# Gate, rank and gather of a top-2 expert dispatch: another order, two more PSUM banks, and unit 0's ends copied by ScalarE

**Profile.** The page is one execution under the profiler, slowest core; times in us unless marked ns, Lnnn a source line. Parts: engine busy times, 40 slices in busy tenths (PEclk is TensorE's granted clock), DMA queues, the critical chain, the costliest instruction groups (busy, mean ns, idle before and its releaser), DMA issues.

```text
span 220.1 us, 3710 instructions
## 1 busy us (share of the span) xinstructions
PE 201.6 (92%) x1312; PEld 121.0 (55%) x1314; DVE 112.9 (51%) x354; ACT 73.1 (33%) x164; POOL 41.5 (19%) x68
## 2 busy tenths in 40 slices
PE   8789997895886999999999999999999999999990
PEld 7668554584782344565565466465445355545580
DVE  0236998668646555633334235135685634235372
ACT  2113866544504043233224224233325234223200
POOL 8324310023750177000000000000000000001750
PEclk9999999998569999999999999999999999999997
DMA  5999999996226189999999999999999994020222
GB/s 191 299 414 406 421 372 420 417 368 237 74 71 162 54 289 369 426 426 400 427 439 401 428 434 411 425 428 417 424 429 407 383 402 137 21 66 18 56 58 73
DMA packets 18926, 66.57 MB, mean 303 GB/s; under 512 B 2179, under 2 KB 11169, under 8 KB 16734
## 3 DMA queue, kind: packets, MB, share of 16 engines
q1 hardware_dynamic: 17758, 64.96, 75.0%
q0 software_dynamic: 1152, 1.40, 2.2%
HBM read 60.83 MB, written 6.49 MB: 306 GB/s over the span
## 4 chain that ended last, share of the span: by engine, by line
PE 70%; DVE 9%; issue 7%; DMA 6%; POOL 3%; SPq 2%; ACT 1%; POOLq 1%; DVEq 0%
PE bank L1120 26%; PE bank L1104 8%; PE bank L1102 8%; PE bank L1110 6%; PE bank L1131 5%; DMA xp<-in_xp 4%; PE bank L1137 3%; PE bank L931 2%; POOL qk_area L414 2%; PE bank L1059 2%; PE bank L1061 1%; DMA qk_area<-results_d,sl 1%; PE bank L987 1%; DVE rsin L604 1%; PE bank L1172 1%
## 5 line engine op out<-in xcount | busy, mean ns | idle before, releaser
L1120 PE MATMUL bank<-ring,xp 128*64 128x512 f32 x272 | 63.7, 597 | 1.4 <-ACT xp L524 1.4
L1120 PEld LDWEIGHTS bank<-ring,xp 128*64 128x64 f32 x272 | 27.1, 137 | 24.4 <-issue 16.0
L712 DVE TENSOR_TENSOR xp<-bank,biases 128x512 f32<-128x512 f32 x34 | 23.4, 691 | 32.0 <-PE bank L1110 31.4
L414 POOL DMA_INDIRECT qk_area<-results_d,sl x8 | 8.1, 1007 | 117.0 <-issue 117.0
L520 ACT ACTIVATE xp<-bank 128x512 f32<-128x512 f32 x17 | 10.2, 598 | 50.0 <-PE bank L1120 50.0
L779 DVE COPY wt<-bank 128x192 f32<-128x192 f32 x17 | 6.1, 358 | 39.2 <-PE bank L1137 39.1
L1110 PEld LDWEIGHTS bank<-cst,xp 128*128 128x128 f32 x136 | 16.6, 141 | 11.7 <-issue 8.7
L1110 PE MATMUL bank<-cst,xp 128*128 128x128 f32 x136 | 20.5, 274 | 1.3 <-ACT xp L516 1.2
L1104 PE MATMUL bank<-ring,xt 128*128 128x512 f32 x34 | 19.1, 645 | 0.0
L1102 PE MATMUL bank<-ring,wt 128*64 128x512 f32 x34 | 18.2, 616 | 0.7 <-DVE xt L708 0.7
L1103 PE MATMUL bank<-ring,wt 128*64 128x512 f32 x34 | 18.2, 616 | 0.0
(11 more groups left out here) (203 smaller groups left out, 303.7 us busy)
## 6 DMA issues: line engine op xcount, KB each, us to landing
ring<-in_experts SPq DMA_DIRECT2D x17, 2048.0 KB, 10.7
ring<-in_experts SPq DMA_DIRECT2D x17, 768.0 KB, 10.8
ring<-in_experts SPq DMA_DIRECT2D x17, 352.0 KB, 6.3
slots_d<-blank SPq DMA_DIRECT2D x2, 1536.0 KB, 23.4
xp<-in_xp SPq DMA_DIRECT2D x4, 384.0 KB, 7.4
kx<-slots_d SPq DMA_DIRECT2D x16, 96.0 KB, 9.2
results_d<-wt SPq DMA_DIRECT2D x14, 96.0 KB, 5.5
wt<-in_wt SPq DMA_DIRECT2D x1, 576.0 KB, 3.9
```

The source lines that it names most:

```text
L414: pool.indirect_dma_start(picked[:, t, k, :], None, results_d, bass.IndirectOffsetOnAxis(ap=sl[:, t, k:k + 1], axis=0), bounds_check=STORE ...
L712: dve.tensor_tensor(out[:].rearrange("p (k s) -> p k s", s=CAP), bank_[:].rearrange("p (k s) -> p k s", s=CAP), pair_bias(pair, k).to_broa ...
L1120: last = mm(bank[2][q, :], h1T[:, k, q], ring[:, s, c:c + HID], start=k == 0, stop=k == HT - 1)
```

**Timings so far.**

| | before |
|---|---|
| time, median of 3 runs | 221.91 us (220.97 to 222.88) |
| time of the profiled execution | 221.89 us |
| its span in the trace | 220.1 us |
| PE (TensorE products) busy | 201.6 us, 92% |
| PEld (TensorE weight loads) busy | 121.0 us, 55% |
| DVE (VectorE) busy | 112.9 us, 51% |
| ACT (ScalarE) busy | 73.1 us, 33% |
| POOL (GpSimd) busy | 41.5 us, 19% |
| share of PE in the chain that ended last | 70% |
| share of DVE in that chain | 9% |
| mean granted TensorE clock | 0.971 |

**Computes.**

```python
scores = softmax(xt @ gate_w.T)                 # 512 x 32
topk_w, topk_idx = top_k(scores, 2)
topk_w = topk_w / (topk_w.sum(-1, keepdims=True) + 1e-20)
h = gelu(einsum('nd,edh->enh', xt, W1) + b1)    # 192 -> 512
h = gelu(einsum('enh,ehg->eng', h, W2) + b2)    # 512 -> 512
z = einsum('eng,egb->enb', h, W3) + b3          # 512 -> 64
out_all = einsum('enb,ebo->eno', z, Wl) + bl    # 64 -> 192
y = (sel * topk_w[:, :, None]).sum(axis=1)      # sel: the two chosen experts' rows
```

**Modification.** The gate of each tile is issued ahead of the rank of the tile before it, and logits go to banks 5 and 6 in turn. `choose` reads its maxima straight from PSUM instead of from a copy in SBUF, and subtracts the maximum for the softmax itself, per tile. The ranks go to banks 1 and 7; the slots of tiles 1 and 2 are computed in one pass of `place`. Unit 0's rows come in two parts: `MAIN` (128 columns, in bank 0), copied by VectorE in one piece, and `ENDS` (64 columns, in bank 3), copied by ScalarE in two; each product of `gather` now moves 64 columns of `mine`, not 128. `layer_1` of unit 0 waits for the ends only ahead of its third pair of products. Unit 1's rows are transposed within unit 0's second layer rather than ahead of it. ScalarE copies `xn2T` of a tile just ahead of building `mine` for tile t-3, where it did so after.

```diff
...
+        GATE = (bank[5][:, 0:E], bank[6][:, 0:E])
+        RANK = (bank[1][:, 0:E], bank[7][:, 0:E], bank[7][:, E:2 * E], bank[1][:, 0:E])
+        MAIN, ENDS = bank[0][:, 0:P], bank[3][:, 0:64]
...
 
             iota_a = const(C_IOTA)
             for stage, t in in_order([(xn_t, 5), (qkv, 10), (q_t, 14), (exp_s, 19.5), (p_t, 21.5),
-                                      (att_t, 27.5), (xn2_t, 34.5), (first_unit, 43.4)]):
+                                      (att_t, 27.5), (xn2_t, 34.5), (first_unit, 43.6)]):
                 stage(t)
 
             def copy_1(u):
...
                 act.wait_ge(hot_ps, n + 1)
                 act.activation(hotT[n if isinstance(n, int) else 0], bank[7][:], ACT.Copy).then_inc(hot_read, 1)
 
-            act.wait_ge(gsub, 1)
+            act.wait_ge(lg_done, TILES)
             act.activation(ge, gs, ACT.Exp).then_inc(gexp, 1)
+            act.wait_ge(tail_ps, 1)
+            for e in range(2):
+                q = slice(64 * e, 64 * e + 64)
+                last = act.activation(xt[q, 0, q], ENDS[q, :], ACT.Copy)
+            last.then_inc(tail_done, 1)
             copy_1(0)
             gelu_1(0)
             copy_1(1)
...
             def choose(t):
 
                 dve.wait_ge(lg_ps, t + 1)
-                dve.tensor_copy(lg[:, t, :], bank[5][:, 0:E]).then_inc(lg_done, 1)
-                dve.wait_ge(lg_done, t + 1)
-                link(dve.max(top[:, t, :], lg[:, t, :]))
-                link(dve.max_index(topi[:, t, :], top[:, t, :], lg[:, t, :]))
+                link(dve.max(top[:, t, :], GATE[t % 2]))
+                link(dve.max_index(topi[:, t, :], top[:, t, :], GATE[t % 2]))
                 link(dve.tensor_tensor(oh[:, t], iota.unsqueeze(1).to_broadcast([P, 2, E]),
                                        topi[:, t, 0:2].unsqueeze(2).to_broadcast([P, 2, E]), ALU.is_equal))
                 dve.tensor_tensor(ohb[:, t, :], oh[:, t, 0, :], oh[:, t, 1, :], ALU.add).then_inc(oh_done, 1)
-
-            def place(t):
-
-                dve.wait_ge(rank_ps, t + 1)
                 if t == 0:
                     dve.wait_ge(sc_ps, TILES)
-                dve.tensor_tensor(ohr[:, t], bank[7][:, 0:E].unsqueeze(1).to_broadcast([P, 2, E]),
-                                  oh[:, t], ALU.mult).then_inc(rank_read, 1)
-                dve.wait_ge(rank_read, t + 1)
-                link(dve.tensor_reduce(rank2[:, t, :], ohr[:, t], AX.X, ALU.add))
-                dve.tensor_scalar(slot2[:, 0, t, :], rank2[:, t, :], float(CAP), NOWHERE, ALU.is_ge, ALU.mult)
-                link(dve.scalar_tensor_tensor(slot2[:, 1, t, :], topi[:, t, 0:2], float(CAP), rank2[:, t, :],
+                dve.tensor_scalar(gs[:, t, :], GATE[t % 2], top[:, t, 0:1], None, ALU.subtract).then_inc(lg_done, 1)
+
+            def place(first, n, rank_bank):
+
+                tiles, wide_ = slice(first, first + n), [P, n, 2, E]
+                dve.wait_ge(rank_ps, first + n)
+                dve.tensor_tensor(ohr[:, tiles], rank_bank.rearrange("p (t e) -> p t e", e=E).unsqueeze(2)
+                                  .to_broadcast(wide_), oh[:, tiles], ALU.mult).then_inc(rank_read, n)
+                dve.wait_ge(rank_read, first + n)
+                link(dve.tensor_reduce(rank2[:, tiles, :], ohr[:, tiles], AX.X, ALU.add))
+                dve.tensor_scalar(slot2[:, 0, tiles, :], rank2[:, tiles, :], float(CAP), NOWHERE, ALU.is_ge, ALU.mult)
+                link(dve.scalar_tensor_tensor(slot2[:, 1, tiles, :], topi[:, tiles, 0:2], float(CAP), rank2[:, tiles, :],
                                               ALU.mult, ALU.add))
-                dve.tensor_tensor(first_sl[:, t, :], slot2[:, 0, t, :], slot2[:, 1, t, :], ALU.add)\
-                    .then_inc(first_done, 1)
+                dve.tensor_tensor(first_sl[:, tiles, :], slot2[:, 0, tiles, :], slot2[:, 1, tiles, :], ALU.add)\
+                    .then_inc(first_done, n)
 
             def first_unit(t):
 
...
             dve.wait_ge(s_rows, 16)
             for stage, t in in_order([(ln1_a, 4.5), (ln1_b, 4.5), (rope, 11),
                                       (keys, 16), (scores, 19.5), (attend, 27), (ln2_a, 31.5),
-                                      (ln2_b, 34), (choose, 39), (place, 42)]):
+                                      (ln2_b, 34)]):
+                if stage is ln2_b and t == TILES - 1:
+                    choose(1)
+                    place(0, 1, RANK[0])
+                if stage is ln2_b and t == 2:
+                    choose(0)
                 stage(t)
+            choose(2)
+            place(1, 2, bank[7][:, 0:2 * E])
+            choose(3)
+            place(3, 1, RANK[3])
             dve.wait_ge(pv_ps, TILES)
             first_unit(TILES - 1)
 
...
                 return b12[:, bass.ds(pair, 1), k, :].rearrange("p u k -> p (u k)").unsqueeze(2)
 
             wide, both = [P, TILES, E], [P, TILES, 2, E]
-            dve.tensor_tensor(gs, lg[:], top[:, :, 0:1].to_broadcast(wide), ALU.subtract).then_inc(gsub, 1)
-            rows_in(0, 0)
+            dve.wait_ge(x_ps, 1)
+            dve.tensor_copy(xm[:, 0, :], MAIN).then_inc(x_done, 1)
 
             dve.wait_ge(rank_ps, TILES + 1)
             link(dve.tensor_scalar(cnti[:], bank[4][:, 0:E], float(CAP - 1), None, ALU.add))
...
                 channels_t(xn2[:, t, :], bank[2]).then_inc(x2_ps, 1)
 
             def gate(t):
-                pe.wait_ge(v_done, TILES) if t == 0 else pe.wait_ge(lg_done, t)
+                if t == 0:
+                    pe.wait_ge(v_done, TILES)
+                elif t == 1:
+                    pe.wait_ge(at_done, TILES)
+                else:
+                    pe.wait_ge(lg_done, t - 1)
                 pe.wait_ge(x2_done, t + 1)
-                o = bank[5][:, 0:E]
+                o = GATE[t % 2]
                 mm(o, xn2T[:, t % 2, 0, :], g0, start=True, stop=False)
                 mm(o, xn2T[0:D1, t % 2, 1, :], g1[0:D1], start=False, stop=True).then_inc(lg_ps, 1)
 
             def rank(t):
 
-                pe.wait_ge(kx0_done, TILES) if t == 0 else pe.wait_ge(rank_read, t)
+                if t == 0:
+                    pe.wait_ge(sub_done, TILES)
+                elif t == 1:
+                    pe.wait_ge(kx0_done, TILES)
+                elif t == 3:
+                    pe.wait_ge(rank_read, 1)
                 pe.wait_ge(oh_done, t + 1)
-                o = bank[7][:, 0:E]
+                o = RANK[t]
                 for t2 in range(t + 1):
                     last = mm(o, trib[:] if t2 == t else onesb[:], ohb[:, t2, :], start=t2 == 0, stop=t2 == t)
                 last.then_inc(rank_ps, 1)
...
 
                 if t == 0:
                     pe.wait_ge(st2, TILES)
+                    pe.wait_ge(pt_done, TILES)
                 pe.wait_ge(mine_last, 1) if t == TILES - 1 else pe.wait_ge(mine_done, 2 * t + 2)
                 for k in range(2):
-                    mm(bank[0][:, 0:P], xn2[:, t, 0:D0], mine[:, t, k, :], start=t == 0 and k == 0, stop=True,
+                    mm(MAIN[:, 0:64], xn2[:, t, 0:D0], mine[:, t, k, 64:P], start=t == 0 and k == 0, stop=True,
                        skip_group_check=True)
-                    last = mm(bank[0][:, P:2 * P], xn2[:, t, D1:D], mine[:, t, k, :], start=False, stop=True,
+                    last = mm(MAIN[:, 64:P], xn2[:, t, D1:D], mine[:, t, k, 0:64], start=False, stop=True,
                               skip_group_check=True)
                 if t == TILES - 1:
                     last.then_inc(x_ps, 1)
-
-            def early_gather(t):
-                if t < TILES - 1:
-                    gather(t)
+                for k in range(2):
+                    mm(ENDS[0:64, :], xn2[:, t, 0:D1], mine[:, t, k, 0:64], start=t == 0 and k == 0, stop=True,
+                       skip_group_check=True)
+                    last = mm(ENDS[64:P, :], xn2[:, t, D0:D], mine[:, t, k, 64:P], start=t == 0 and k == 0, stop=True,
+                              skip_group_check=True)
+                if t == TILES - 1:
+                    last.then_inc(tail_ps, 1)
 
             def keep_warm(products):
 
...
             pe.wait_ge(s_wt, 16)
             for stage, t in in_order([(embed, 0), (xn_t, 5), (qkv, 8.5), (qk_t, 14), (scores, 17.5),
                                       (p_t, 21.5), (values, 25), (att_t, 27.5), (project, 30.5),
-                                      (xn2_t, 34.5), (gate, 37.5), (rank, 40.5), (early_gather, 47)]):
-                stage(t)
+                                      (xn2_t, 34.5), (gate, 36.9)]):
+                if t < 2 or stage not in (xn2_t, gate):
+                    stage(t)
+            rank(0)
+            xn2_t(2)
+            gate(2)
+            rank(1)
+            xn2_t(3)
+            rank(2)
+            gate(3)
+            gather(0)
+            rank(3)
+            gather(1)
+            gather(2)
 
 
             pe.wait_ge(att_done, TILES)
...
                 pe.wait_ge(s_lo[s], arrived)
```

(15 more changed lines are left out.)

**Effect.** The edit cost 2.6% of the run time.

| | changed kernel | kernel before |
|---|---|---|
| median time | 228.31 us (226.11 to 231.63) | 222.39 us (220.97 to 225.06) |
| ratio to before | 1.0255, 95% interval 1.0138 to 1.0372 | |
| span of the profiled execution | 226.7 us | 220.1 us |
| mean granted TensorE clock | 0.951 | 0.971 |
| TensorE busy | 210.2 us | 201.6 us |

What follows compares the result with a forecast made beforehand. Ahead of unit 0's first expert product, VectorE's chain of small steps, then TensorE's half-clock gathers, were taken to bound the kernel. Gains of 2.2 + 0.4 = 2.6 us, with 0.3 taken off for the clock; forecast 219.6 us, range 217.6 to 221.8.

Steps and rivals of the forecast that it cites:

- VectorE's chain gets shorter, and the last one-hot sum comes 1.3 us sooner: Ahead of unit 0: four logit copies and one pass of slots leave VectorE's chain; last tile's sum about 1.3 us sooner.
- ScalarE sets the pace of the gathers, and the last one ends near 63.0 us instead of 65.2: Unit 0's gathers: each pair of masks costs ScalarE about 1.5 us; last gather ends near 63.0 us, not 65.2.
- Only one copy ahead of the first expert product, 0.4 us less: Ahead of unit 0's first expert product: copies fall from 0.71 us to 0.29, another 0.4 us gained.
- 0.3 us taken off for the clock: Ahead of unit 0: the gain is cut by 0.3 us because TensorE's clock may rise a little later.
- The strongest way to end slower: Unit 0's layers 1 and 2 at half speed, up to 5 us more, about 224.5 us; slower by over 1%: chance 0.08.
- the gain of 2.2 us at the gathers: Unit 0's gathers: the 2.2 us term of the forecast sum, with the last gather's end near 63.0 us instead of 65.2.
- The clock may rise a little later: Ahead of unit 0: TensorE is less densely busy, so its clock may rise a little later; 0.3 us taken off.
- Unit 1's rows are wanted only within layer 2: Unit 0's layer 2: unit 1's rows are needed only within it, which hides a scatter end perhaps 0.5 us later.
- The scatter ends perhaps 0.5 us later: Scatter, last issue at 63.69 us before: ends no sooner, perhaps 0.5 us later, hidden by layer 2.

Runs made afterwards that it cites:

- the sixth: Changed kernel with unit 1's rows ahead of layer 2, plus two bf16 products of 512 columns after each of the first three tiles' gathers: 229.83 us, ratio 1.0278.

**Why the prediction was wrong.**

The forecast was 219.6 us, faster by 1%; the kernel took 228.31 us, slower by 2.6%.

**Main cause.** The new gather of unit 0's rows, in products that move 64 columns instead of 128, kept TensorE at half clock (1.2 GHz) through the gathers and into the experts. Put alone into the kernel before it made it slower by 2.9% (228.65 us). Taken out of the changed kernel it brought 228.31 us down to 223.77. The moved columns are the main part of it, and not the added products: with the ends left out, so that the gather had as many products as before, the clock still stayed at half to the end of unit 0's layer 1, and the kernel took 226.0 us. A second, smaller loss came from moving the transposes of unit 1's rows into unit 0's second layer. With both undone the kernel took 219.87 us, 1.1% faster than before.

Step by step:

- **VectorE's chain gets shorter, and the last one-hot sum comes 1.3 us sooner: right.** It came at 58.95 us instead of 59.57. That trace was 0.8 us late from the start (tile 1's normalised rows at 49.66 us, before at 48.84), so the stage itself gained 1.4 us.
- **ScalarE sets the pace of the gathers, and the last one ends near 63.0 us instead of 65.2: wrong, the step that failed first.** It ended at 67.9 us. ScalarE had tile 2's masks ready at 60.6 us, and TensorE began that tile's gather at 63.3. TensorE stayed the bound. The forecast counted the halved columns as lighter work and had no term for the ends (the 64 channels of each expert that go to bank 3), whose products the kernel before did not have. Measured, two products took 0.43 us at half clock with either width, and the ends added 0.62 us for each of the three tiles ahead of the last. The four gathers up to the main part's end took 9.7 us (58.16 to 67.89) instead of 6.7 (58.52 to 65.20). The Trainium skill, page "TensorE: Matmul & The Clock Gate", section "LDWEIGHTS (loading the stationary operand)", says that a weight load takes time in proportion to the stationary operand's columns. The traces agree in kind: the main products kept 128 stationary columns and their pace of 0.21 us each, and the ends, with 64, followed each other every 0.10 us, in pairs.
- **Only one copy ahead of the first expert product, 0.4 us less: right.** The copy took 0.29 us in place of 0.71.
- **0.3 us taken off for the clock: the term that was mis-sized most.** At half clock unit 0's layer 1 took 3.4 us (68.52 to 71.90) instead of 2.15. The clock fell again after it, and with the rows transposed ahead of layer 2 that layer took 5.30 us instead of 3.65. That is 1.2 and 1.65 us; with the 3.0 us of the gather itself it makes 5.9 us, close to the 5.5 us that the new gather cost between two kernels that both have these rows ahead of layer 2 (225.34 and 219.87 us).
- **The strongest way to end slower, the thinner gathers never raising the clock, for 224.5 us: it came, at a chance of 0.08 for a kernel slower by over 1%, and was not the whole loss.** The kernel took 3.8 us more than that. The 224.5 us still had the gain of 2.2 us at the gathers in it, and nothing for the ends or for VectorE's later arithmetic.
- **The clock may rise a little later because TensorE is less densely busy ahead of unit 0: the reason was wrong.** From 60 to 71 us TensorE was busy for 11.0 of 11 us, at 0.50 of its clock. The Trainium skill, page "TensorE: Matmul & The Clock Gate", section "Part 1: The HAM clock gate", says that the gate follows how busy the engine has been recently. Busy as the profile counts it does not show that here: with the gather's ends left out, gathers of the same number of products, equally busy and about equally long (7.5 and 6.7 us), ended with the clock at half where each moved 64 columns, and at full clock where each moved 128.
- **Unit 1's rows are wanted only within layer 2, which hides the scatter's end: right for TensorE, wrong for VectorE.** The transposes themselves did not wait. But VectorE's program has 4.0 us of slot arithmetic between the copies of unit 1's and unit 2's rows, and it now ran after layer 2's third quarter. Unit 2's layer 1 waited for it, 1.2 us of idle TensorE in the changed kernel. Moving the transposes back ahead of layer 2 took 3.0 us off by the medians (228.31 to 225.34 us) and 2.3 us by the ratios; of the 3.2 us between the two spans, 1.7 us arose behind the start of the gathers and 1.4 us ahead of it, where the two programs are the same. With the gather of before, the transposes within layer 2 cost 3.9 us (223.77 against 219.87), but there a second stretch at half clock, from 69.7 to 73.1 us, is part of the price, and no run separates the two.
- **The scatter ends perhaps 0.5 us later: too low, and harmless.** Its last issue came at 65.41 us, 1.7 later, of which 0.8 is that trace's own lateness. It matters once the rest is mended: with the old gather and the rows ahead of layer 2, the scatter and the read of unit 1's rows ended last ahead of layer 2, at 69.17 us.

Open stays why the clock falls a second time, between 69 and 78 us, in four of the six variants and in the changed kernel, and not in the kernel before nor in the variant that was faster (in the sixth it had not yet risen). In one of the four the clock had risen early, ahead of 63 us, so a late rise is not needed for it. Open also stays why products that move fewer columns hold the clock down, and what mix of products would have brought it back.

**What to carry to other kernels.**

Halving the columns that a product moved did not shorten it here, where each still loaded 128 columns of weights (0.43 us for two either way): read the spacing of the products from the chain before counting columns. Where a stage runs at half clock, read what the engine did before the clock rose, and treat that dense stretch as part of what the next stage costs; a lighter form of it can cost as much behind it (here 2.9 us) as in it (3.0 us). When work of one engine moves into the middle of another stage, follow what stands behind it in the program of a third engine; here 4.0 us of VectorE's arithmetic came to stand in front of the copies that TensorE needed.

**What the runs showed that was not expected.**

- TensorE was busy without a gap from 60 to 71 us at half clock. Both kernels whose gather moved 128 columns and that had the new order of gates and ranks were back at full clock ahead of 63 us, after 7 us at half clock; with 64 columns it took 14 us (without the ends) and 17 us (with them). With the order of before it took 10 us (128 columns) and 20 us (64 columns). These times are from the fall to the rise, worked out from the granted clock of windows of one microsecond.
- Products of 128x128 f32 weights followed each other every 0.21 us at half clock, whether they moved 64 or 128 columns.
- Two bf16 products of 512 columns after each of three gathers cost what they take, 0.97 us a pair, and did not bring the clock back sooner: it stayed at half for 27 us, until well into unit 0's layer 2.
